# First product in SBUF, output weights transposed from SBUF, and expert weights gathered in fp32 in twelve pieces

### What is the reference?

```python
def layer(x):                                # x [8, 2048, 2048] fp32
    xn = layernorm(x)
    return x + attn(xn) + ffn(xn)

def attn(h):                                 # one head of width 2048
    q, k, v = split(h @ w_qkv.T + b_qkv)
    probs = softmax(q @ k.T / sqrt(2048))
    return (probs @ v) @ w_out.T + b_out

def ffn(h):
    ht = rmsnorm(h) * rms_weight
    topv, topi = top_k(softmax(ht @ router_w), 2)    # 8 experts, FF = 1024
    topv = topv / sum(topv)
    moe = sum over the two experts e of
          topv[e] * ((silu(ht @ w_gate[e]) * (ht @ w_up[e])) @ w_down[e])
    sh = (silu(ht @ sw_gate) * (ht @ sw_up)) @ sw_down
    return moe + sh
```

### Which lines change?

Blocks 0 to 15 are evicted into four SBUF tiles `Au`, in the place of `rga`, and blocks 16 to 31 read them there; the store to and load from `A_d` are gone. Layernorm gets other buffers, two x tiles in place of three, one `htb` in place of two, and is spread over blocks 4 to 15. The output weights are loaded, cast, into SBUF tiles `wrs` and transposed from there, in place of a cast copy in DRAM. The copy of the experts' down weights to bf16 in DRAM is gone; gate, up and down are gathered from the fp32 inputs, cast on the way, each in four pieces of rows (gate and up were in two each, down in two halves of columns). PE's down product runs over k outside and the four columns inside, and the product of the gate and up halves is written in another order of columns to match.

```diff
-STAGE_B = (33, 35, 37, 39, 41, 43, 45, 49, 51, 53, 55, 57, 58, 59)
+LN_AT = {4: (0,), 5: (1,), 6: (2, 3), 7: (4,), 8: (5, 6), 9: (7,), 10: (8, 9), 11: (10,), 12: (11, 12),
+         13: (13,), 14: (14,), 15: (15,)}
...
-    wg_rows = i_wg.rearrange("e (p h j) f -> (e p h) (j f)", p=128, h=2)
-    wd_rows = d_wd.rearrange("e p h j d -> (e p h) (j d)")
+    wg_rows = i_wg.rearrange("e (p h j) f -> (e p h) (j f)", p=128, h=4)
+    wd_rows = i_wd.rearrange("e (p h j) d -> (e p h) (j d)", p=128, h=4)
...
+        Au = [at(f"Au{i}", 64 + 16 * i, [128, 8192], BF16) for i in range(4)]
-        lu = [at(f"lu{i}", o, [128, 8192], BF16) for i, o in enumerate((128, 144, 164))]
+        lu = [at(f"lu{i}", o, [128, 8192], BF16) for i, o in enumerate((128, 144))]
+        wrs = [at(f"wrs{i}", 164 + 4 * i, [128, D], BF16) for i in range(4)]
-        xch = [at(f"xch{i}", 64 + 8 * i, [128, D], F32) for i in range(3)]
+        xch = [at(f"xch{i}", 164 + 8 * i, [128, D], F32) for i in range(2)]
+        htb = at("htb", 188, [128, D], BF16)
... PE, blocks
-                L = lu[q % 3] if b < 48 else xT[q - 12]
+                L = lu[q % 2] if b < 16 or 32 <= b < 48 else Au[q - 4] if b < 32 else xT[q - 12]
... PE, gate_up
-                        if k % 8 == 0:
+                        if k % 4 == 0:
...
-                            if k == 7 and n == 1:
+                            if k in (3, 7, 11) and n == 1:
                                 last.then_inc(s_gh if part == 0 else s_uh, 1)
... PE, down
+                for k in range(8):
+                    if k % 2 == 0:
...
+                    for c in range(4):
+                        o = k * D + c * 512
                         last = te.matmul(bank(psB, c), hT[i % 2][:, k * 128:(k + 1) * 128], dn[:, o:o + 512],
                                          start=(k == 0), stop=(k == 7))
+                        if k in (1, 3, 5) and c == 3:
+                            last.then_inc(s_dh, 1)
+                        elif k == 7:
+                            last.then_inc(s_dmm, 1)
... DVE and ACT, evac
+                if b == 16 and m == 0:
+                    ve.wait_ge(s_xo[0], 16 * 8)
+                    ve.wait_ge(s_xo[1], 16 * 8)
+                    ve.wait_ge(s_ho, 16 * 16)
+                if b < 16:
+                    k = (b // 4) * 4 + m
+                    ve.tensor_copy(Au[b % 4][:, k * 512:(k + 1) * 512], ps).then_inc(s_evD, 1)
... DVE, h_mul
-                ve.tensor_mul(hb[i % 2][:, n * 512:(n + 1) * 512], sil[:, n * 512:(n + 1) * 512],
-                              bank(psA, 2 + n)).then_inc(s_h, 1)
+                ve.tensor_mul(v3(hb[i % 2], 8)[:, :, n * 64:(n + 1) * 64].rearrange("p j q -> p q j"),
+                              sil[:, n * 512:(n + 1) * 512].rearrange("p (q j) -> p q j", j=8),
+                              bank(psA, 2 + n).rearrange("p (q j) -> p q j", j=8)).then_inc(s_h, 1)
... ACT, store
-                if b < 16:
-                    sc.dma_start(out=d_A[n, :, u * 4:(u + 1) * 4, :], in_=v3(ev[b % 3], 4)).then_inc(s_st[b % 3], 16)
... GpSimd
-            def load_a(q, u):
-            def stage_piece(e, piece):
+            def load_wout(g):
+                if g == 0:
+                    gp.wait_ge(s_xn, 16)
+                    gp.wait_ge(s_ht, 16)
+                else:
+                    gp.wait_ge(s_WO[g - 1], 64)
+                for t in range(4 * g, 4 * g + 4):
+                    gp.dma_start(out=wrs[t % 4][:, :], in_=i_wout[t * 128:(t + 1) * 128, :]
+                                 ).then_inc(s_wr4[t % 4], 16)
...
-                    gp.indirect_dma_start(out=gu[:, c * 8192:(c + 1) * 8192], out_offset=None, in_=wg_rows if c < 2 else wu_rows,
+                    gp.indirect_dma_start(out=gu[:, c * 4096:(c + 1) * 4096], out_offset=None, in_=wg_rows if c < 4 else wu_rows,
...
-            def dn_half(i, h):
-                gp.wait_ge(s_dmm, 4 * (i - 1) + 2 * h + 2)
+            def dn_quarter(i, h):
+                gp.wait_ge(s_dh, 3 * (i - 1) + h + 1) if h < 3 else gp.wait_ge(s_dmm, 4 * i)
...
-                    gp.indirect_dma_start(out=dn[:, h * 8192:(h + 1) * 8192], out_offset=None, in_=wd_rows,
+                    gp.indirect_dma_start(out=dn[:, h * 4096:(h + 1) * 4096], out_offset=None, in_=wd_rows,
...
                 if i < TL:
-                    gp.wait_ge(s_gh, i + 1)
-                    chunk(i + 1, 0)
+                    for c in range(3):
+                        gp.wait_ge(s_gh, 3 * i + c + 1)
+                        chunk(i + 1, c)
... SyncE
             for t in range(NT):
-                if t >= 1:
-                    sp.wait_ge(s_mm, 4 * t)
+                if t < 2:
+                    sp.wait_ge(s_mm, 4 * (2 + t))
+                else:
+                    sp.wait_ge(s_xn, t - 1)
+                    sp.wait_ge(s_ht, t - 1)
+                sp.dma_start(out=xch[t % 2][:, :], in_=i_x[t * 128:(t + 1) * 128, :]).then_inc(s_x[t % 2], 16)
                 if t >= 1:
-                    ln_out(t - 1)
-            ln_out(15)
+                    ln_store(t - 1)
+                if t == 14:
+                    xn_group(0)
+            xn_group(1)
+            ln_store(15)
+            xn_group(2)
             xn_group(3)
...
+                if t % 4 == 0:
+                    sp.wait_ge(s_mm, 4 * (20 + t))
                 sp.dma_start_transpose(v3(rga[t // 4], 16)[:, :, (t % 4) * 128:(t % 4 + 1) * 128],
-                                       d_wout[t * 128:(t + 1) * 128, :]).then_inc(s_WO[t // 4], 16)
+                                       wrs[t % 4][:, :]).then_inc(s_WO[t // 4], 16)
```

More of the change, by code:

```diff
@@ L94, in build_nc @@
         s_R = [S(f"wk_in{i}") for i in range(4)]
-        s_L = [S(f"lu_in{i}") for i in range(3)]
+        s_L = [S(f"lu_in{i}") for i in range(2)]
         s_X = [S(f"xnT_in{i}") for i in range(4)]
         s_WO = [S(f"woT_in{i}") for i in range(4)]
-        s_wc = [S(f"wout_cast{i}") for i in range(4)]
+        s_wr4 = [S(f"wout_in{i}") for i in range(4)]
         s_mm = S("block_mm")
@@ L108, in build_nc @@
         s_bb = S("bias_cast")
-        s_x = [S(f"x_in{i}") for i in range(3)]
+        s_x = [S(f"x_in{i}") for i in range(2)]
         s_v2 = S("var_done")
@@ L116, in build_nc @@
         s_xo = [S(f"xn_out{i}") for i in range(2)]
-        s_ho = [S(f"ht_out{i}") for i in range(2)]
+        s_ho = S("ht_out")
+        s_kf = S("iota_in")
         s_wr = S("router_in")
@@ L128, in build_nc @@
         s_bo = S("bo_out")
-        s_sg = [S(f"expert_staged{i}") for i in range(NE)]
         s_bi = S("bias_in")
@@ L143, in build_nc @@
         s_y = [S(f"y_out{i}") for i in range(2)]
[L144 to L147, removed]
+        s_gh = S("gate_quarter")
+        s_uh = S("up_quarter")
+        s_dh = S("down_quarter")
+        s_ld = [S(f"chunk_in{c}") for c in range(8)]
+        s_ldd = [S(f"dn_in{h}") for h in range(4)]
         s_smm = S("score_mm")
@@ L167, in build_nc @@
         vv = at("vv", 64, [128, 16 * D], BF16)
-        lu = [at(f"lu{i}", o, [128, 8192], BF16) for i, o in enumerate((128, 144, 164))]
+        lu = [at(f"lu{i}", o, [128, 8192], BF16) for i, o in enumerate((128, 144))]
+        wrs = [at(f"wrs{i}", 164 + 4 * i, [128, D], BF16) for i in range(4)]
         ev = [at(f"ev{i}", 180 + 4 * i, [128, 2048], BF16) for i in range(3)]
-        xch = [at(f"xch{i}", 64 + 8 * i, [128, D], F32) for i in range(3)]
[L171 to L174, removed]
+        xch = [at(f"xch{i}", 164 + 8 * i, [128, D], F32) for i in range(2)]
+        xnb = [at(f"xnb{i}", 180 + 4 * i, [128, D], BF16) for i in range(2)]
+        htb = at("htb", 188, [128, D], BF16)
+        wrow = at("wrow", 192, [128, D], F32)
         dn = at("dn", 128, [128, 8 * D], BF16)
@@ L200, in build_nc @@
         gidx = small("p", "gidx", [128, 4 * NS], I32)
-        didx = small("p", "didx", [128, 2 * NS], I32)
         sidx = small("p", "sidx", [128, NS], I32)
@@ L261, in build_nc @@
         rw = [small("r", f"rw{i}", [128, NS], F32) for i in range(4)]
-        rd = [small("r", f"rd{i}", [128, NS], F32) for i in range(2)]
         eq = small("r", "eq", [128, NS], F32)
@@ L290, in _ @@
                 q, n = b // 4, b % 4
-                L = lu[q % 3] if b < 48 else xT[q - 12]
+                L = lu[q % 2] if b < 16 or 32 <= b < 48 else Au[q - 4] if b < 32 else xT[q - 12]
                 R = rgb[n] if b < 16 else xT[n] if b < 32 else rga[n] if b < 48 else wT[n]
                 ps = psA if b % 2 == 0 else psB
-                if 0 < q < 12 and n == 0:
-                    te.wait_ge(s_L[q % 3], 16 * (q // 3 + (1 if q % 3 else 0)))
+                if n == 0 and q in (1, 2, 3, 8, 9, 10, 11):
+                    te.wait_ge(s_L[q % 2], l_need(q))
+                elif n == 0 and 4 <= q < 8:
+                    free(8 + q, 2)
+                    free(8 + q, 3)
                 if b < 4:
@@ L401, in down @@
                         te.wait_ge(s_yev, 4 * (i - 1) + c + 1)
-                    for k in range(8):
```

(160 more changed lines are left out.)

64 lines of the change are left out of this document (22 added, 42 removed).

### What did one profiled run look like?

How to read it: one execution, slowest core, us unless ns; L and a number is a source line. 1 busy time by engine, 2 the same in 40 slices (tenths; PEclk the granted TensorE clock), 3 DMA queues, 4 the chain that set the end, 5 groups by cost and what they waited for, 6 DMA issues and landing times.

```text
span 3172.9 us, 32169 instructions; the slowest of 8 cores (3103.2 to 3172.9 us)
## 1 busy us (share of the span) xinstructions
PE 2595.5 (82%) x12655; PEld 1184.6 (37%) x12891; DVE 655.9 (21%) x1046; ACT 301.2 (9%) x346; POOL 416.3 (13%) x402
## 2 busy tenths in 40 slices
PE   5599027999795997999957688696886979899999
PEld 2245003444342443444423233243342434344444
DVE  0344001111200111121111111121111111344445
ACT  0344002101000000011100000000000101000000
POOL 1000000000400000000012222131221312111101
PEclk8799558999897998999978899898998989999999
DMA  9888999628999879222397967859768682877777
GB/s 136 208 218 167 96 104 232 119 60 127 98 111 190 134 121 162 69 74 81 92 144 143 205 138 184 158 157 189 186 163 160 167 203 87 267 234 219 227 230 216
DMA packets 427171, 497.69 MB, mean 157 GB/s; under 512 B 294144, under 2 KB 351632, under 8 KB 409616
## 3 DMA queue, kind: packets, MB, share of 16 engines
q0 software_dynamic: 136368, 247.23, 43.2%
q1 hardware_dynamic: 244096, 140.38, 24.1%
q10 hardware_dynamic: 46560, 108.02, 10.0%
HBM read 1113.45 MB, written 162.57 MB: 402 GB/s over the span
## 4 chain that ended last, share of the span: by engine, by line
PE 69%; DMA 17%; SPq 10%; another core or an unknown queue 2%; issue 2%; ACT 0%; DVEq 0%; DVE 0%; POOL 0%; ACTq 0%; POOLq 0%
PE psA L383 21%; PE psA L348 11%; PE psB L348 11%; DMA gu<-w_up,gidx 10%; PE psB L404 10%; PE psB L439 7%; PE psA L425 6%; SPq L1052 6%; DMA gu<-w_up 2%; DMA gu<-sw_up 1%; DMA gu<-w_gate,gidx 1%; DMA dn<-wd_d,didx 1%; DMA wT<-W_d 1%; DMA xch<-x 1%
## 5 line engine op out<-in xcount | busy, mean ns | idle before, releaser
L383 PE MATMUL psA<-gu,tokT 128*128 128x512 bf16 x3463 | 823.1, 398 | 235.3 <-DMA gu<-w_up,gidx 98.8
L383 PEld LDWEIGHTS psA<-gu,tokT 128*128 128x128 bf16 x3520 | 353.0, 102 | 681.7 <-issue 316.7
L404 PE MATMUL psB<-dn,hT 128*128 128x512 bf16 x1706 | 390.5, 382 | 32.9 <-DMA dn<-w_down 17.6
L678 DVE TENSOR_TENSOR hb<-sil,psA 128x512 bf16<-128x512 bf16 x110 | 70.7, 684 | 1031.6 <-PE psA L383 1031.6
L404 PEld LDWEIGHTS psB<-dn,hT 128*128 128x128 bf16 x1760 | 172.9, 98 | 241.9 <-issue 37.3
L348 PE MATMUL psA<-xT,lu 128*128 128x512 bf16 x502 | 115.9, 391 | 140.2 <-DMA lu<-A_d 137.3
L439 PE MATMUL psB<-vv,PT 128*128 128x512 bf16 x1005 | 222.5, 379 | 1.0
L425 PE MATMUL psA<-xT,tokT 128*128 128x512 bf16 x1003 | 222.4, 380 | 1.1
L686 DVE COPY yb<-psB 128x512 f32<-128x512 f32 x220 | 152.2, 692 | 233.6 <-PE psB L404 230.5
L819 ACT ACTIVATE sil<-psA 128x512 bf16<-128x512 f32 x110 | 59.7, 595 | 1327.5 <-PE psA L383 1327.5
L439 PEld LDWEIGHTS psB<-vv,PT 128*128 128x128 bf16 x1024 | 100.2, 98 | 120.8
(11 more groups left out here) (150 smaller groups left out, 1450.0 us busy)
## 6 DMA issues: line engine op xcount, KB each, us to landing
y_d<-yb ACTq DMA_DIRECT2D x78, 512.0 KB
wd_d<-w_down POOLq DMA_DIRECT2D x14, 2048.0 KB, 35.1
xch<-x SPq DMA_DIRECT2D x16, 1024.0 KB, 15.0
ysh_d<-yb ACTq DMA_DIRECT2D x32, 512.0 KB
pre<-x SPq DMA_DIRECT2D x16, 1024.0 KB, 4.8
ysh<-ysh_d SPq DMA_DIRECT2D x16, 1024.0 KB, 9.9
out<-pre ACTq DMA_DIRECT2D x64, 256.0 KB, 10.6
lu<-w_qkv POOLq DMA_DIRECT2D x7, 2048.0 KB, 37.8
```

The costliest lines, as they stand in the source:

```text
L383: last = te.matmul(bank(psA, 2 * part + n), tokT[i % 3][:, k * 128:(k + 1) * 128], gu[:, o:o + 512], start=(k == 0), stop=(k == 15))
L404: last = te.matmul(bank(psB, c), hT[i % 2][:, k * 128:(k + 1) * 128], dn[:, o:o + 512], start=(k == 0), stop=(k == 7))
L678: ve.tensor_mul(hb[i % 2][:, n * 512:(n + 1) * 512], sil[:, n * 512:(n + 1) * 512], bank(psA, 2 + n)).then_inc(s_h, 1)
```

### How fast was the old version?

| what | before |
|---|---|
| time, median of 3 runs (lowest to highest) | 3185.75 us (3168.06 to 3188.6) |
| profiled execution: its time, its span | 3174.93 us, 3172.9 us |
| spans of the eight cores | 3103.2 to 3172.9 us |
| PE busy, share of the span | 2595.5 us, 82% |
| DVE, ACT, POOL busy | 655.9, 301.2, 416.3 us |
| DMA moved | 497.69 MB, 157 GB/s |
| PE idle before gate and up (L383) | 235.3 us |
| DMA issues of `lu<-A_d` and `wout_d<-w_out`, to landing | 118.2, 131.7 us |

### What did the forecast say?

Three stretches of PE idle were taken to bound the kernel: ahead of block 16, early behind DVE, and at block 48. 112 + 30 + 30 - 18 = 154 us, plus some 15 for the clock, gave 3,015 us, range 2,940 to 3,090.

### Did it help?

The edit saved 6.0% of the run time.

The changed kernel takes 2996.32 us (median) against 3187.18 us before: a ratio of 0.9396, 95% interval 0.9332 to 0.9461. The forecast was 3,015 us. In some executions of these kernels the cores of one die show a lower granted clock and the time is longer; ratios are of the other executions. The profiled execution took 2996.17 us, its span 2994.2 us (3174.93 and 3172.9 us before).

What follows compares the result with a forecast made beforehand.

Steps and rivals of the forecast that it cites:

- a sum of 154 us saved: Whole kernel: 112 us ahead of block 16, 30 early, 30 at block 48, less 18 lost in the experts.
- some 15 us for the clock: Whole kernel: a clock that falls less after a shorter wait may add some 15 us of gain.
- 112 us of the 157.3 us: Ahead of block 16: reload removed, 16 xT transposes take 96 us, mostly hidden by six blocks; 45 us of wait left.
- slowed each transpose to 9.0 us: xT transposes landed in 9.0 us each beside the reload and w_out copy; PT transposes, from SBUF, in 4.3 us.
- The estimate of 6 us each: Ahead of block 16: each of 16 xT transposes takes an estimated 6 us once the reload is gone, 96 us together.
- The early wait: Early, PE waits 37.8 us for DVE behind the first x tile; layernorm behind block 4 removes about 30.
- block 48: PE waits 37.9 us for wT, whose stores share queues with the expert staging; without staging 30 us goes.
- A net loss of 18 us of waiting: Expert stage: fp32 down costs 42 us, finer gate and up pieces give 24 us, net 18 us lost.
- 42 us more for down in fp32: Expert stage: only down doubles in bytes, costing about 6 us at each of seven experts.
- 24 us less for gate and up in finer pieces: Expert stage: eight quarters in place of four halves for gate and up give some 3 us per expert.
- Twelve gathers: Expert tiles: twelve gathers of about 1 us a tile fit in POOL's 21 us.

### Why was the prediction right, and where its reasons were not?

The forecast of 3,015 us, from a sum of 154 us saved and some 15 us for the clock, was met at 2996.32 us (3187.18 before). Its direction and size held. Two reasons did not: what it took for the cause of the largest wait, and where the experts lose their time.

**The main cause of the gain: the copy of w_out to bf16 in DRAM is gone, not the reload of the first product.** The forecast said that the change "removes the reload outright", and counted 112 us of the 157.3 us that PE waited ahead of blocks 16 to 19 (137.3 put down to the reload, 20.0 to the transposed xn). The wait did go, to 24.0 us, somewhat more than counted. But with only the w_out copy put back in the changed kernel, no reload in it, PE again waited 112.8 us in one line for the transposed xn, and the kernel took 3123.93 us: 127.6 of the 191 us gained are the copy's. And in the kernel before with only the copy moved to blocks 18 to 21, the reload landed in 12.7 us in place of 118.2. The start of block 16 (mean of the cores) tells the two apart: 456 us with the copy and the reload, 439 with the copy and no reload, 314 with the reload and the copy out of its way, 306 with neither. So taking the reload away is worth at most some 8 to 17 us at that point, and these differences hold the other changes ahead of it too; taking the copy away is worth some 133 to 142.

The step that misled is taking the name of the releaser (a load from `A_d`) for the cause. The forecast did name the copy, but only as what slowed each transpose to 9.0 us, a median; the first four transposes together held SyncE's queue for 118.94 us. The trace of before had the rest: GpSimd sat 95.73 us ahead of the last piece of the copy, and the reload was issued 1.6 us after that piece. That the sum came out is in this part luck: the change takes away the reload and the copy together.

Moving the copy alone was not enough. At blocks 18 to 21 it met the last transposes, which took 144.39 us, and the time did not change (ratio 1.0006). At blocks 20 to 23, with the transposes of w_out held until it had landed, it met none, but 93.2 us of wait came at block 32 and only 1.5% was gained (ratio 0.9855). The change replaces it by loads into SBUF, whose 16 pieces landed in 12.9 us (median). Those loads in the kernel before, with the reload left in, were not run.

**The transposes.** The estimate of 6 us each was right: 6.1 us median.

**The early wait and block 48.** The 37.8 us behind the first x tile fell by 24.3 (about 30 forecast), and the 37.9 us for wT went entirely (30 forecast). The forecast put the latter down to the staging of the experts' down weights to bf16 in DRAM. That is right: with this staging put back alone the wait for wT was 43.6 us on core 5. Its reason, that the stores share the queues with the staging, is not what the traces show: ACT issues the stores on its queue, GpSimd the staging on its own. Blocks 32 to 63 became 45 us shorter on the mean core; the wait for wT is 28.3 of them there, and a wait for the shared expert's first weights 9.3; with the staging put back they took 86 us longer on the mean of cores 4 to 7 (58 to 151 us on the single cores, in one execution).

**The experts.** A net loss of 18 us of waiting was forecast: 42 us more for down in fp32, 24 us less for gate and up in finer pieces. The stage became 22.9 us longer on the mean core (1479.6 to 1502.5 us), and the two waits moved about as forecast: the gathered down by 39.3 us (10.2 to 49.5), gate and up of the eight experts by -28.6 (189.5 to 160.9). But the waits for the shared expert's weights and for expert 0's down, which the sum left out, fell too, by 21.9 and 6.5 us, so that PE waited 17 us less in all, some 8 of them within the stage. The loss is in the products: on core 5 PE was busy for 1280.08 us in place of 1251.26 for the same work, at a granted clock of 0.90 in place of 0.92. So the net figure was met by luck. The fp32 down is what costs: the kernel in which half of the gathered down is not fetched took 44 us less, and the expert stage with down staged to bf16 was 94 us shorter (1507.3 to 1413.1 us, cores 4 to 7), a run that also differs in how the bytes arrive; there PE's busy time on core 5 was back at 1249.83 us. That stage is 66 us shorter than before (1478.8 us), so with down in bf16 the finer pieces and the new order of loads give more than the 24 us forecast. Why the granted clock is lower with the fp32 down, though PE waits less in all than before, was not tried.

**Twelve gathers.** They fit in a tile, as forecast: tiles without a new expert took 21.17 us, the period of before, and an expert stage with the same 499 us of GpSimd work was 87.4 us shorter on one core once down came as bf16.

**The clock.** The granted mean on the profiled cores rose from 0.911 to 0.931 of full speed, with PE no longer idle through 137 us; in a stretch of 50 us in which PE stood still the granted clock was 0.50, the lower of its two levels (1.2 GHz). In the expert stage it fell. No run measures the forecast's 15 us by themselves.

### What carries over to other kernels?

When a wait names a load, look at what stood ahead of that load in its issuer's program and what else the DMA engines carried then: here the named load was delayed by a copy that nobody waited for yet. Keep bulk copies from DRAM to DRAM away from transposing DMAs, or replace them by loads to SBUF, and test the suspect by moving it alone: if the wait follows it, it is the cause. Staging weights to a narrower type is paid in the stage that hosts the copy; compare that (86 us here, cores 4 to 7 of one execution) with what the smaller gathers give (94 us on the same cores) before taking either. And when a stage becomes longer, look at PE's busy time and its granted clock beside the waits: here PE waited no longer in all, and its products became slower.

### What did the runs show of the hardware?

- A copy from DRAM to DRAM with a cast and DMA transposes from DRAM move less together than either does without the other. Four transposes held the queue for 11.82 to 33.69 us without the copy and for 118.94, 144.39 and 123.97 us beside it in three kernels. In the second of these all DMA together fell to 59 GB/s, from 264 with the transposes and without the copy, while the busy share rose to 1.51; with the copy and without transposes it was 105 to 109. Why packets take so long then stays open. The Trainium skill, in "DMA: Bandwidth & Descriptors", section "Issuing engines are not separate DMA queues", says that DMAs of all issuing engines run on the same 16 engines and interleave; the runs fit that, since a copy issued by GpSimd slowed transposes issued by SyncE from 11.82 to 123.97 us in otherwise the same kernel. The Trainium skill, in "DMA: Bandwidth & Descriptors" under "Rules for kernel authors", says that "A transpose next to ordinary DMAs needs nothing". That is about right results; for time, these runs say otherwise.
- A copy from DRAM can hold up its issuer: GpSimd's fourth piece of the copy went out after 95.73 us of idle time beside transposes, and after 71.35 us with no transposes beside it. What it waited for the profile does not show.
- The product of the gate and up halves, written with a step between neighbours, took 2,540 ns on DVE in place of 684. In tiles without a new expert it cost nothing visible: their period stayed at 21.17 us.
